# Indexed writes of a graph kernel's edge records without a largest index

## The diff under test

The 320 indexed writes of the records no longer name a largest index (`bounds_check`). The other indexed transfers of the kernel, which read rows for the experts, keep theirs. Nothing else differs; the places that are written are the same.

```diff
                 for k in range(b * BC, (b + 1) * BC):
                     pool.indirect_dma_start(out=rec_d, out_offset=bass.IndirectOffsetOnAxis(ap=place_e[:, k:k + 1], axis=0),
-                                            in_=rec_b[:, k, :].bitcast(F32), in_offset=None, bounds_check=128 * NCH - 1,
+                                            in_=rec_b[:, k, :].bitcast(F32), in_offset=None,
                                             oob_is_err=True).then_inc(scat[b % 2], 16)
```

## What the kernel has to compute

```python
w_out = jax.ops.segment_sum(edge_w, src, num_segments=n)
w_in = jax.ops.segment_sum(edge_w, dst, num_segments=n)
c = edge_w * jax.lax.rsqrt(w_out[src] * w_in[dst])
...
msg = xs[src] * c[:, None]
agg = jax.ops.segment_sum(msg, dst, num_segments=n)
...
x = x + gnn(layernorm(x), edge_weight, W, b, src, dst) + attention(layernorm(x))
x = x + experts(layernorm(x))
```

## Baseline

| | before |
|---|---|
| time, median of 3 runs (lowest to highest) | 1557.67 us (1556.6 to 1559.88) |
| profiled execution: time, span | 1556.15 us, 1554.4 us |
| TensorE (PE) busy | 1382.9 us, 89% of the span |
| VectorE (DVE) busy | 932.6 us, 60% |
| GpSimd (POOL) busy | 620.2 us, 40% |
| ScalarE (ACT) busy | 477.9 us, 31% |
| mean granted TensorE clock | 0.949 of full speed |

### Its profile

The page is one execution under the profiler, slowest core; times in us unless marked ns, Lnnn a source line. Parts: engine busy times, 40 slices in busy tenths (PEclk is TensorE's granted clock), DMA queues, the critical chain, the costliest instruction groups (busy, mean ns, idle before and its releaser), DMA issues.

```text
span 1554.4 us, 23040 instructions
## 1 busy us (share of the span) xinstructions
PE 1382.9 (89%) x7624; PEld 1148.9 (74%) x7624; DVE 932.6 (60%) x1945; ACT 477.9 (31%) x980; POOL 620.2 (40%) x558
## 2 busy tenths in 40 slices
PE   2789988899989978898899999549999999999996
PEld 1667877788878756676677777329798798898894
DVE  7876566665657069889866553883634625526431
ACT  2352011220112146556532222203423423324320
POOL 1788788888888842222211111021123123022111
PEclk8899999899999989999999999558999999999998
DMA  8202122212212412000024343226657458457531
GB/s 234 57 3 57 5 68 36 61 34 55 57 19 36 125 31 61 14 1 2 1 68 133 105 135 128 83 72 161 190 140 222 137 158 240 138 162 228 143 89 36
DMA packets 68595, 144.69 MB, mean 93 GB/s; under 512 B 19196, under 2 KB 29604, under 8 KB 68517
## 3 DMA queue, kind: packets, MB, share of 16 engines
q1 hardware_dynamic: 43628, 103.51, 21.9%
q0 software_dynamic: 22896, 38.65, 11.7%
q10 hardware_dynamic: 1993, 1.51, 0.4%
HBM read 113.63 MB, written 32.26 MB: 94 GB/s over the span
## 4 chain that ended last, share of the span: by engine, by line
PE 49%; POOL 23%; issue 13%; DVE 10%; ACT 2%; DMA 1%; POOLq 0%; DVEq 0%; SPq 0%
POOL rec_d L749 22%; PE P L1335 13%; PE P L1336 13%; PE P L1337 13%; PE P L1499 5%; DVE ohd L1063 2%; PE P L1608 2%; PE P L1554 1%; DVE adj L1091 1%; PE P L1491 1%; DVE hits L1237 1%; DVE ohs L1063 1%; ACT mvt L581 1%; PE P L1547 1%; ACT P L587 0%
## 5 line engine op out<-in xcount | busy, mean ns | idle before, releaser
L749 POOL DMA_INDIRECT rec_d<-rec_b,place_e x320 | 407.0, 1272 | 133.5 <-issue 133.5
L1335 PE MATMUL P<-s_hi,xt_hi 128*125 128x512 f32 x480 | 204.1, 425 | 22.6 <-DVE s_lo L913 12.2
L1337 PE MATMUL P<-s_hi,xt_lo 128*125 128x512 f32 x480 | 190.8, 397 | 0.0
L1336 PE MATMUL P<-s_lo,xt_hi 128*125 128x512 f32 x480 | 190.6, 397 | 0.0
L1335 PE MATMUL P<-ex_hi,s_hi 128*128 128x392 f32 x512 | 176.8, 345 | 5.2 <-PE P L1337 5.2
L1336 PE MATMUL P<-ex_lo,s_hi 128*128 128x392 f32 x512 | 175.3, 342 | 0.0
L811 POOL DMA_INDIRECT out<-arow,places_tok x32 | 41.5, 1296 | 334.1 <-DVE arow L1309 325.2
L1337 PE MATMUL P<-ex_hi,s_lo 128*128 128x392 f32 x512 | 174.6, 341 | 0.0
L1298 DVE TENSOR_TENSOR gf<-sg,P 128x392 f32<-128x392 f32 x32 | 18.0, 563 | 201.3 <-ACT sg L690 201.3
L763 POOL TENSOR_TENSOR mvt<-ohd,rl_b 128x252 f32<-128x252 bf16 x104 | 64.2, 617 | 165.6 <-DVE ohd L1063 165.6
L1499 PE MATMUL P<-mvt,ohs 128*125 128x128 f32 x832 | 122.5, 292 | 4.5 <-issue 0.2
(11 more groups left out here) (264 smaller groups left out, 2768.9 us busy)
## 6 DMA issues: line engine op xcount, KB each, us to landing
raw<-wmain SPq DMA_DIRECT2D x32, 512.0 KB, 5.2
raw<-wpre SPq DMA_DIRECT2D x32, 512.0 KB, 5.4
raw<-wgate SPq DMA_DIRECT2D x32, 512.0 KB, 4.3
raw<-wpost SPq DMA_DIRECT2D x32, 512.0 KB, 4.7
rec_d<-rec_b,place_e POOLq DMA_INDIRECT x320, 2.6
attn_d<-sa SPq DMA_DIRECT2D x8, 625.0 KB
xin<-x SPq DMA_DIRECT2D x10, 448.0 KB
xt<-x SPq DMA_DIRECT2D x10, 448.0 KB
```

The lines of the kernel that those rows point to most:

```text
L749: pool.indirect_dma_start(out=rec_d, out_offset=bass.IndirectOffsetOnAxis(ap=place_e[:, k:k + 1], axis=0), in_=rec_b[:, k, :].bitcast(F32) ...
L1335: mm(out, lh, rh, start=first, stop=False)
L1336: mm(out, lh, rl_, start=False, stop=False)
L1337: return mm(out, ll, rh, start=False, stop=last)
```

## A guess before measuring

GpSimd's 320 indexed writes were taken to bound the kernel through TensorE's stop; 1557.7 - 8.7 (stop) - 2 (slow clock) = 1547.0 us, range 1543 to 1559, with chances of 0.54 faster, 0.33 within 0.2% and 0.13 slower.

## Timing with the edit

New time over old: 0.9964, so close to no change.

| | before | after |
|---|---|---|
| time, median of 12 runs each (lowest to highest) | 1555.82 us (1552.09 to 1559.88) | 1551.15 us (1544.67 to 1554.9) |
| ratio after to before, 95% interval | | 0.9964 [0.9949, 0.9979] |
| profiled execution: span | 1554.4 us | 1546.9 us |
| mean granted TensorE clock | 0.949 | 0.957 |
| instructions | 23040 | 22720 |

The kernel became faster by 0.2 to 0.5% of its time. A second build of the same program, which one of the experiments turned out to be, gave 0.9983 [0.9970, 0.9995], 4.0 us between the medians. So the gain is some 3 to 6 us: 5.6 and 2.6 us by the two ratios, 4.7 and 4.0 us between the medians.

What follows compares the result with a forecast made beforehand.

Steps and rivals of the forecast that it cites:

- What bounds: GpSimd's 320 indexed writes, 43.1 to 547.4 us, set the pace; TensorE stands still 8.7 us at its first group of edges.
- the 320 register moves: Moves of 29 ns on GpSimd, about 12 writes ahead of the writes; removing them alone should bring nothing.
- a test inside the write: Perhaps a test of 125 indices inside each 1.21 us write; without it each write becomes 30 ns or more shorter.
- The term that was too large: Each GpSimd write 30 ns or more shorter, removing TensorE's 8.7 us stop and some 2 us of slow clock.
- the stop: TensorE's wait of 8.7 us at the first group of edges, until the first one-hot tile is there; goes entirely.
- The limit: At TensorE's first group of edges, no more than 8.7 and 2 us can be gained; TensorE is then last to arrive.
- the slow clock: TensorE's granted clock of 0.50 for some microseconds behind the stop; its going was worth some 2 us more.

## Looking back

### Why the prediction was right in its path and too large in its size

**What bounds.** The prediction said that 320 indexed writes, issued by GpSimd one behind the other, end so late that TensorE, whose order is fixed, stands still for 8.7 us in front of the first group of edges. This held. With the last three of the writes left out, and the largest index kept, the kernel took 1550.71 us, against 1555.92 of the kernel before beside it (0.9970 [0.9957, 0.9983]), as much as with the change itself (1551.15 us, 0.9964 [0.9949, 0.9979]).

**What is removed.** It said that the 320 register moves cost nothing and that a test inside the write would be the gain. The first held, and the gain is inside the write: with the largest index kept in a register that is set once, 319 moves were gone, the writes had a median of 1208 ns and the time was 1.0007 [0.9993, 1.0021] of before. Without the largest index the median is 1187 ns, against 1212 before. The main cause of the outcome is therefore GpSimd's shorter work on each write: the last one ended 4.06 us earlier in the trace, and the first group of edges came 4.06 us earlier. Whether it is the comparison of 125 indices or the reading of the register that went away, no run separates.

**The term that was too large.** It said that every write would become 30 ns or more shorter, that the stop would go entirely, and that this was worth 8.7 + 2 = 10.7 us. The median write became 25 ns shorter and the mean one only 12 (1272 to 1260 ns). Over 320 writes that is 4 us, not 8.7. So a stop remained (3.4 us, as TensorE also came to it 1.2 us later than before), and TensorE still ran at a granted clock of half speed behind it; the shorter slow stretch gave 0.8 us instead of 2, and nothing in a second build of the same program. Together 4.9 us, and the time fell by 4.7 us between the medians. That the forecast of 1547.0 us is only 4.2 us off, although the saving was put 6.0 us too high, is luck: it started from 1557.7 us, the median of three runs, where twelve gave 1555.82.

**Where half of the 25 ns went.** The trace shows writes that became longer by what VectorE does beside them. Here are GpSimd's writes of the kernel after, and VectorE's instruction beside them (start, us):

```profile
492.32 1.19 POOL L749 DMA_INDIRECT rec_d<-rec_b,place_e  x1 [0.30 <-issue]
493.81 1.35 POOL L749 DMA_INDIRECT rec_d<-rec_b,place_e  x1 [0.30 <-issue]
495.46 1.50 POOL L749 DMA_INDIRECT rec_d<-rec_b,place_e  x1 [0.30 <-issue]
497.27 1.18 POOL L749 DMA_INDIRECT rec_d<-rec_b,place_e  x1 [0.30 <-issue]
```

```profile
493.42 2.49 DVE L913 TENSOR_TENSOR s_lo<-raw,s_hi 128x512 fp32r<-128x512 f32 x4
```

The two writes that begin while VectorE works on `raw` and `s_hi` take 1.35 and 1.50 us, their neighbours 1.18 and 1.19. Of the 320 writes 109 before and 106 after overlap this instruction or one of the three that make a block's one-hot tile, compare its edges and pick its counts (all with two inputs in SBUF). These had a mean of 1.364 us before and 1.371 after: they became no shorter. The others had 1.225 and 1.204 us, 20 ns less, and 212 x 20 ns is about the 4 us that were found. A second trace of each kind agrees: 1.364 and 1.223 us in the kernel before once more, 1.381 and 1.202 in the second build of the kernel after.

The held writes, too, have less work, but wait longer. A write that is over 1.25 us long and begins while one of these instructions runs ends a nearly constant time behind that instruction, whenever it began: 1.083 us (median of 42) before, 1.060 after. One such pair, VectorE's one-hot tile and the write, first before, then after:

```profile
63.18 1.19 DVE L885 TENSOR_TENSOR bkt_oh<-iotab,bkt 125x1000 bf16<-125x1000 bf16 x1
63.80 1.66 POOL L749 DMA_INDIRECT rec_d<-rec_b,place_e  x1 [0.30 <-issue]
```

```profile
63.15 1.19 DVE L885 TENSOR_TENSOR bkt_oh<-iotab,bkt 125x1000 bf16<-125x1000 bf16 x1
63.59 1.81 POOL L749 DMA_INDIRECT rec_d<-rec_b,place_e  x1 [0.30 <-issue]
```

The write of after begins 0.21 us earlier and ends only 0.06 us earlier, because VectorE's instruction ends when it did. So what is saved between two holds can be given back at the next, which the prediction, for which all 320 writes were alike, left out. The gain grew in steps: the 1st write starts 0.09 us earlier than in before, the 131st still 0.09, the 151st 2.0, the 241st 1.8 and the last 4.04 us. This was read from the traces, and not tried by moving those instructions. By the Trainium skill, "SBUF — State Buffer", sections "Who interferes with whom" and "Summary: rules for kernel authors", a VectorE instruction with two SBUF inputs contends with a GpSimd instruction that reads SBUF, and the second to issue is blocked until the first is done. The trace agrees where such an instruction still has 0.2 us or more to run when the write begins: 42 of 43 of these writes are longer than 1.25 us after; of the other 63 that overlap only 4 are.

**The limit.** It said that no more than 10.7 us can be gained at this place. Without the last ten writes, and without the largest index, the writes ended 23.6 us earlier and the kernel took 1542.45 us, 0.9934 [0.9910, 0.9957], that is 7 to 14 us less than before. In its trace the stop is gone, VectorE waits 13.4 us for TensorE instead, and the groups of edges come 11.8 us earlier. So the limit is the stop and the slow clock, about as it was put; by the third group of edges in that trace the slow clock was worth 3 us (11.8 less the 8.8 by which the first matmul of the groups moved) rather than 2.

**What stays open.** With every other write without a largest index, in one build, the medians were 1206 and 1198 ns and the time 0.9989 [0.9977, 1.0001] of before. The saving is there: among the writes that VectorE's four instructions do not overlap, the means are 1.227 us with the index and 1.208 without, 19 ns apart in one execution. But the last write ended only 0.7 us earlier than in before, as the writes that overlap them were longer on average (1.374 us) than in before (1.364): the saving does not add up write by write, and in the trace it is waited away at the holds. Why the median without the index is 1198 ns there and 1187 in a stream of one kind is not known. In the builds with writes left out, the median was some 7 to 15 ns shorter than in the full builds of their kind (1197 with the test, 1180 without), which is not explained either.

### What to carry to other kernels

A stream of small indexed writes is paid for by GpSimd's time on each instruction (some 1.2 us and a gap of 0.3 here), so a few nanoseconds on each of hundreds count, but only where the last of them is what another engine waits for, and only up to the length of that wait. Size such a change by the mean and not by the median of the instructions: where another engine holds some of them up, what was saved ahead of the hold can be waited away in it. A saved register move is worth nothing where the moves run ahead of the work (319 fewer moves here: 1.0007 [0.9993, 1.0021] of the time).

### What the runs showed of the hardware

- In the kernels with all 320 writes of one kind, an indexed write of 125 records of 16 bytes takes GpSimd 1182 ns at the least without a largest index and 1202 ns with one (1172 and 1190 where ten or three writes were left out), and 0.30 us lie between two of them in both cases.
- A write that is held up by a VectorE instruction with two inputs in SBUF ends some 1.06 us behind that instruction without a largest index and 1.08 us with one, whenever it began.
- Kinds of write that alternate come closer to each other: 1206 and 1198 ns, against 1208 to 1212 and 1187 in streams of one kind.
- Behind a stop of TensorE of 3.4 us the granted clock was at half (0.50 from 553 to 559 us); without the stop, with ten writes left out, it stayed at 1.00 there.
